# A hybrid state-space block: VectorE makes du*B for the half states 1, 3, 5 to 15 instead of 3, 5 to 17

### What does this kernel compute?

```python
def step(h, inp):
    d_t, B_t, C_t, u_t = inp
    dA = jnp.exp(d_t[:, :, None] * A)
    h = dA * h + d_t[:, :, None] * B_t[:, None, :] * u_t[:, :, None]
    y = jnp.einsum('bdn,bn->bd', h, C_t)
    return (h, y)
...
h0 = jnp.zeros((b, D_INNER, D_STATE), dtype=u.dtype)     # D_INNER 256, D_STATE 16
_, ys = lax.scan(step, h0, ...)                          # over L = 1024 steps
y = ys.transpose(1, 0, 2) + u * D
```

### What was edited?

Both lists have eight half states, seven of them the same. Half state 17 now is copied by ScalarE and turned back by TensorE, half state 1 is multiplied by VectorE. The loop ahead of a pass, which turned back the scans up to 4 without looking, leaves out those (2 and 3) that VectorE multiplies.

```diff
-        MUL_Q = (3, 5, 7, 9, 11, 13, 15, 17)
+        MUL_Q = (1, 3, 5, 7, 9, 11, 13, 15)
         TURNED = [v for v in range(NU) if v // 2 not in MUL_Q]
...
                 for v in range(len(LATE) if carry else 0, AHEAD):
-                    turn_back(b, v)
+                    if v in TURNED:
+                        turn_back(b, v)
```

### What does the profiler show before the change?

One profiled execution on the slowest core, in us unless ns is written; L12 is line 12 of the kernel. 1 busy time (PEld: TensorE's weight loads), 2 busy tenths in 40 slices (PEclk: granted clock), 3 DMA queues, 4 the chain that ended last, 5 costly groups with the idle time before them and its releaser, 6 DMA issues. The chain is left out here.

```text
span 646.5 us, 10705 instructions
## 1 busy us (share of the span) xinstructions
PE 527.5 (82%) x3424; PEld 417.8 (65%) x3424; DVE 558.6 (86%) x813; ACT 485.7 (75%) x936; POOL 490.5 (76%) x471
## 2 busy tenths in 40 slices
PE   4755987886879889888998998768897798888775
PEld 3324855575766657766675777646875678677764
DVE  3075999998799999979998988999999759999983
ACT  1347968999897899989899998979894544665341
POOL 2011999879889987999998799998998485778532
PEclk9987899999899999999999979899799978999875
DMA  5150524221343323133333224443320000001011
GB/s 162 37 156 1 163 98 115 78 89 62 103 152 101 112 79 86 63 121 129 121 118 87 76 62 121 134 129 102 97 68 2 0 1 2 2 17 33 18 33 32
DMA packets 39803, 51.08 MB, mean 79 GB/s; under 512 B 5250, under 2 KB 18884, under 8 KB 39748
## 3 DMA queue, kind: packets, MB, share of 16 engines
q1 hardware_dynamic: 38612, 50.38, 25.7%
q10 hardware_dynamic: 1136, 0.02, 0.1%
HBM read 47.77 MB, written 2.62 MB: 78 GB/s over the span
## 5 line engine op out<-in xcount | busy, mean ns | idle before, releaser
L465 POOL TENSOR_TENSOR hC<-h,c_all 128x512 f32<-128x512 f32 x254 | 341.8, 1367 | 51.2 <-issue 29.6
L1394 PE MATMUL p_y<-ident,hC 128*128 128x128 f32 x1024 | 158.2, 280 | 24.4 <-POOL hC L465 17.3
L634 ACT ACTIVATE dA<-delta,a_neg 128x512 f32<-128x512 f32 x256 | 168.1, 713 | 11.2 <-DVE h L960 11.1
L960 DVE TENSOR_TENSOR_SCAN h<-dA,h_last,p_tr 128x512 f32<-128x512 f32 x128 | 156.2, 1259 | 11.4 <-PE p_tr L1380 8.6
L625 ACT ACTIVATE duB<-duT,b_tok 128x256 f32<-128x256 f32 x384 | 162.8, 498 | 2.5 <-PE p_tr L1380 2.4
L960 DVE TENSOR_TENSOR_SCAN h<-dA,p_tr 128x512 f32<-128x512 f32 x128 | 149.7, 1200 | 13.1 <-ACT dA L634 8.4
L1394 PEld LDWEIGHTS p_y<-ident,hC 128*128 128x128 f32 x1024 | 121.4, 144 | 53.2 <-POOL hC L465 32.7
L1380 PE MATMUL p_tr<-ident,duB 128*128 128x128 f32 x768 | 120.8, 284 | 30.5 <-ACT duB L625 18.3
L1380 PEld LDWEIGHTS p_tr<-ident,duB 128*128 128x128 f32 x768 | 91.7, 146 | 69.0 <-issue 37.6
L1297 PE MATMUL p_a<-xnT,w_conv 128*128 128x512 f32 x128 | 63.3, 595 | 0.0
L900 DVE TENSOR_TENSOR p_tr<-z_exp,b_all 128x512 f32<-128x512 f32 x64 | 57.2, 894 | 0.0
(11 more groups left out here) (193 smaller groups left out, 848.4 us busy)
## 6 DMA issues: line engine op xcount, KB each, us to landing
c_all<-bc_scratch SPq DMA_DIRECT2D x128, 256.0 KB, 3.2
b_all<-bc_scratch SPq DMA_DIRECT2D x32, 256.0 KB, 3.6
x_in<-in_L_attn_a_x_dram SPq DMA_DIRECT2D x4, 512.0 KB, 4.7
x_res<-in_L_attn_a_x_dram SPq DMA_DIRECT2D x8, 256.0 KB, 4.2
out_dram<-ob SPq DMA_DIRECT2D x7, 256.0 KB, 2.3
h<-in_L_attn_a_conv_w_dram SPq DMA_DIRECT2D x1, 512.0 KB, 6.2
bc_scratch<-xdbl SPq DMA_DIRECT2D x4, 128.0 KB, 3.2
h<-in_L_attn_a_W_in_dram SPq DMA_DIRECT2D x1, 256.0 KB, 5.0
```

The source lines that it names most:

```text
L465: pool.tensor_tensor(hC[:, k, :], h[:, k, :], c_all[:, q % NC, :], ALU.mult).then_inc(s_hC, 1)
L634: nc.scalar.activation(dA[:, q % NQ, dt, :], delta[:, first:first + HALF], ACT.Exp, scale=a_neg[:, dt * NS + i:dt * NS + i + 1]).then_inc( ...
L960: nc.vector.tensor_tensor_scan(h[:, k, :], dA[:, q % NQ, dt, :], p_tr[:, k, :], h_last[:, v - HU:v - HU + 1] if half else 0.0, ALU.mult, A ...
L1394: last = nc.tensor.matmul(p_yT[:, at:at + P], hC[:, k, t * P:(t + 1) * P], ident[:, :], is_transpose=True, start=(v % HU == 0 and t % 2 == ...
```

### What were the times without the change?

| | |
|---|---|
| median of 3 runs | 656.02 us (653.84 to 656.48) |
| the profiled execution's own time | 648.54 us |
| its span in the trace | 646.5 us |
| mean granted clock of TensorE | 0.942 |
| VectorE busy | 558.6 us (86%) |
| TensorE busy, matmuls | 527.5 us (82%) |
| GpSimd busy | 490.5 us (76%) |
| ScalarE busy | 485.7 us (75%) |

### Did it help?

Run time went up by 1.1%.

The changed kernel took 658.6 us (655.48 to 663.39, 7 runs) against 653.84 us (650.66 to 656.48, 7 runs) of the one before: ratio 1.0112, interval 1.0075 to 1.0149. That is 7.3 us more, 4.9 to 9.7, by the ratio; the two medians by themselves differ by 4.8 us.

What follows compares the result with a forecast made beforehand. It took VectorE to limit first halves and the last half, ScalarE the other second halves. Terms +5.1, +4.8 and -1.2 gave +8.7 us, reduced to +7 for vanishing waits: 663 us, 656 to 668.5 in 8 cases of 10.

Steps and rivals of the forecast that it cites:

- ScalarE is the fuller engine in a second half, so each becomes longer by the 1.7 us of its copies: Second halves of three passes: half state 17's copies on ScalarE lengthen each by 1.7 us, +5.1 us.
- a pair of products costs 1.6 us in a first half, +4.8 us: First halves, limited by VectorE: half state 1's two products add 0.5, 1.1, 1.6 and 1.6 us over four passes.
- The 1.2 us back in the last half: Last half, where VectorE is full and ScalarE has room: losing half state 17's products gives 1.2 us back.
- The 1.7 us taken off for waits at the turn of a pass: Turns of passes, where PE, GpSimd and ScalarE wait for each other: some cost vanishes, +8.7 taken as +7 us.
- The way to the other side: Pass starts: ScalarE's first copies come 1.7 us sooner, products fill VectorE's idle time; 651 us; over 0.5% faster, chance 0.13.

### Why was the prediction right?

The prediction was slower, 663 us, +7 on 656 us; measured were +7.3 us (ratio 1.0112, 1.0075 to 1.0149). In microseconds the changed kernel's 658.6 lie 4.4 below the 663, because the kernel before came out at 653.84 over seven runs. Sign and size of the change held, and so did the part of the mechanism that half state 17 costs where ScalarE has to copy it. That the sum hit +7 is in part luck. It had +5.1 for the second halves of three passes, -1.2 for the last half, +4.8 for the first halves and -1.7 for waits in which some of it would vanish. In the trace these halves came to +4.2, +0.4 and +1.25, together +5.8, and the remaining 1.5 of the 7.3 us lie outside the passes.

- **The main cause: half state 17 on ScalarE.** With it alone moved to ScalarE the kernel took 658.11 us, 0.81% (0.46 to 1.17) or 5.3 us more than before; with half state 1 alone moved to VectorE 654.7 us, 0.28% (0.03 to 0.53) or 1.8 us more. The two together give about the 1.12%. So most of the cost was that of the half state that VectorE gave away, not of the one it took over, though the two intervals overlap a little. The prediction had the two nearly even, 5.1 less 1.2, and 4.8.
- **The step "ScalarE is the fuller engine in a second half, so each becomes longer by the 1.7 us of its copies".** The second halves of the first three passes grew by 1.6, 2.3 and 0.3 us in the trace, so neither the even size nor the reason was right. Most of the time is lost at one place, scans 32 to 36 in the middle of a pass (+1.0, +1.45 and +0.3 us in the three passes of the changed kernel, +1.0, +1.45 and +1.6 with half state 17 alone moved), through a chain of three engines. ScalarE comes there from 4 us of silu and two table loads of 1.28 us and meets the additional copies (1.69 us). Its tanh copy, which also empties a bank of PSUM, therefore comes later. TensorE needs that bank before it can make the second part of xdbl, a product for the next sequence. Behind it in TensorE's order stands the last sum of the first half's y, and VectorE waits for this sum before it multiplies it by the gate (2.5 and 3.4 us in the second and third pass). With the tanh copy moved ahead of one half state, the same work on every engine, the second half of the second pass took 57.70 instead of 60.39 us, below the 58.12 of before, and the whole kernel +0.60% (0.29 to 0.90) instead of +1.12%. With three of the four additional copies left out, and TensorE's work kept, the loss at this place fell from 1.45 to 0.25 us in the second pass. Had ScalarE's amount of work been the limit, that gain would have been lost again by the end of the half. In the first pass, which has no tanh copy, the chain is shorter: TensorE's turning back of scan 34 (the matmuls that put ScalarE's copies into p_tr) waits for the copies of half state 17, and the sums stand behind it. This was read from the trace and no run tested it.
- **The step "a pair of products costs 1.6 us in a first half, +4.8 us".** This term was mis-sized: the four first halves together are 1.25 us longer (-0.6, -0.1, +0.9, +1.0), and with half state 1 alone moved the kernel took +1.8 us. There are two reasons. In the first pass VectorE had been waiting for ScalarE (1.11 us and 0.49 us), so the products went into idle time and the pass gained; the prediction saw this but not its size. And the products at the start of a pass are not the 1.06 and 0.77 us of those later in the half: they take 0.67 to 0.68 us each. The long ones are those that overlap GpSimd's small copy of h_last (the state at the end of a half) between two of its products: 26 of the 64 in the kernel before do, with 1.08 us in the mean, and the 33 beside GpSimd's products alone take 0.67 to 0.79. The products at the start of a pass meet no such copy. In the third and fourth pass the first four scans are therefore 0.96 us longer, and not 1.6.
- **The 1.2 us back in the last half** came as said at one place: scans 32 to 36 of the last pass are 1.21 us shorter. Of this 0.4 are lost again at scans 38 to 40, in every kernel with half state 17 moved. The other 1.2 us of what the end of that half was longer in this trace stand beside TensorE's granted clock, 0.87 in the last 13 us against 1.00 before; with half state 17 alone moved the end was 1.1 longer at a clock of 0.87, and 0.4 with three of its four copies left out, at 1.00.
- **The 1.7 us taken off for waits at the turn of a pass.** Nothing of the kind is seen: the pieces that end in a turn of a pass are 0.55 and 0.82 us longer and 0.02 shorter. The 0.8 us at the end of the second pass stand beside a stretch of TensorE at 1.2 GHz that none of the other five traces has there (granted clock 0.92 against 1.00 in the last 13 us of the pass).
- **The way to the other side**, idle time at the start of a pass being filled, was real in the first pass (-0.6 us) and, in part, in the second, where the first half ended level. In the other two passes VectorE had no such idle time.

What the traces leave open: about 2 of the 5.8 us in the passes (0.8 and 1.2) go with low stretches of the clock, and whether the change shifts these on average wasn't tried. Of the 10.1 us between the two spans, 3.1 arise before the first scan and 1.1 behind the last, in stretches of equal code. The late first scan is found in all four kernels with half state 17 moved (1.9 to 3.2 us late, at a granted clock of 0.84 or 0.69 from 29 to 40 us against 1.00) and not with half state 1 alone (59.76 us as before), so it may belong to the change; with one trace of each that isn't shown. So the 5.3 us of half state 17 alone are explained by its passes only as far as 3.2.

### What carries over to other kernels?

Moving work from one engine to another can cost at the place where it is put into the queue, not only in its total: look for what stands behind it in that engine's order, then for what stands behind the instruction that waits for it on the next engine. Here a bank that a side job needed, in the same queue as the main stream, carried a 1.7 us delay across three engines. Take the duration of an operation from a place with the same neighbours: the same product cost 0.67 or 1.06 us, by what GpSimd did beside it. And where whole times scatter by 1%, the starts of the same instruction in two traces show shifts of tenths of a microsecond; look at the granted clock of a piece before its shift is put down to the change.

### What did the runs show of the hardware?

- A VectorE product of two operands (PSUM from two SBUF tensors, 128x512 float32) took 0.67 us beside one GpSimd product, 0.76 on average when two GpSimd products met in it, and 1.08 when the small copy (0.2 to 0.65 us) stood between them. The Trainium skill ("SBUF — State Buffer", section "SBUF: two separate sides") states that a VectorE operation with two SBUF inputs and a GpSimd operation that reads SBUF exclude each other on a shared pair of ports, for the whole instruction. The trace shows a dependence on what GpSimd does, but not that the one fully blocks the other: 33 of 64 products ran beside GpSimd products of 1.3 us each and took 0.67 to 0.79 us.
- Stretches of TensorE at 1.2 GHz went with little in the first halves of passes three and four, where kernels with and without one agree within 0.05 us, and with much at the end of a pass: 7 us at a granted 0.54 stand beside 3.5 us more in the last piece (0.4 of them found without a low stretch too), one of 3.4 us in the first pass's end beside 1.25 to 1.4 us, one of 3.4 us at the end of the second beside 0.8 us. In the last of these a group of four 128x128 matmuls took 1.06 to 1.12 us instead of 0.60 to 0.66.
